# A fused text and token kernel: weight masking in rounds of its own, encoding between the turned blocks, token groups a batch later

**Trace summary.** One profiled execution on the slowest core, in us unless ns is written; L12 is line 12 of the kernel. 1 busy time (PEld: TensorE's weight loads), 2 busy tenths in 40 slices (PEclk: granted clock), 3 DMA queues, 4 the chain that ended last, 5 costly groups with the idle time before them and its releaser, 6 DMA issues.

```text
span 1031.2 us, 14744 instructions
## 1 busy us (share of the span) xinstructions
PE 947.7 (92%) x4658; PEld 466.2 (45%) x4658; DVE 693.9 (67%) x1549; ACT 455.6 (44%) x780; POOL 373.4 (36%) x492
## 2 busy tenths in 40 slices
PE   3393589999999999999999999999999999999998
PEld 2151344544544454445445444544545444444443
DVE  6979978676677668676766776586768454444432
ACT  3783453434444444444444444444434455354321
POOL 3899689750192048007401910570084000000000
PEclk9997599999999999999999999999999999999999
DMA  8750122223222333332222224233222233322512
GB/s 270 257 148 13 28 66 63 67 62 67 62 67 61 77 69 88 73 74 66 61 66 61 66 61 94 58 82 87 61 61 62 62 79 90 78 62 62 123 42 62
DMA packets 184548, 81.39 MB, mean 79 GB/s; under 512 B 171840, under 2 KB 175040, under 8 KB 184512
## 3 DMA queue, kind: packets, MB, share of 16 engines
q1 hardware_dynamic: 184512, 80.94, 32.2%
HBM read 18.00 MB, written 20.97 MB: 38 GB/s over the span
## 4 chain that ended last, share of the span: by engine, by line
PE 47%; DVE 21%; ACT 10%; issue 8%; POOL 6%; DMA 4%; SPq 2%; DVEq 0%; ACTq 0%; POOLq 0%
PE psB L418 8%; PE psB L420 8%; PE psB L419 8%; PE psA L402 6%; PE psA L404 6%; PE psA L403 6%; DVE s L819 4%; DMA h_rows_lo<-s_lo 3%; DVE hrow L965 3%; PE psT L437 3%; ACT z L610 3%; DVE prod L811 2%; DVE s_lo L826 2%; DVE prod L807 2%; SPq L276 1%
## 5 line engine op out<-in xcount | busy, mean ns | idle before, releaser
L402 PE MATMUL psA<-w_hi,s_hi 128*128 128x512 f16 x640 | 243.6, 381 | 1.9 <-DVE w_lo L789 1.8
L404 PE MATMUL psA<-w_hi,s_lo 128*128 128x512 f16 x640 | 243.2, 380 | 0.0
L403 PE MATMUL psA<-w_lo,s_hi 128*128 128x512 f16 x640 | 243.2, 380 | 0.0
L418 PE MATMUL psB<-w_hi,z_hi 128*128 128x512 f16 x624 | 237.7, 381 | 3.7 <-DVE w_lo L789 3.7
L419 PE MATMUL psB<-w_lo,z_hi 128*128 128x512 f16 x624 | 237.7, 381 | 0.0
L420 PE MATMUL psB<-w_hi,z_lo 128*128 128x512 f16 x624 | 237.7, 381 | 0.0
L580 ACT ACTIVATE s_hi<-s 128x256 f16<-128x256 f32 x160 | 66.3, 414 | 236.5 <-DVE s L819 235.1
L610 ACT ACTIVATE z<-hrow,row_mean 128x1024 f32<-128x1024 f32 x80 | 91.9, 1148 | 137.6 <-DVE row_mean L946 69.5
L1284 POOL TENSOR_TENSOR zg<-zp,ones 128x80 f32<-128x80 f32 x16 | 6.1, 384 | 352.9 <-PE psT L437 352.8
L953 DVE SCALAR_TENSOR_TENSOR hrow<-psB,ws,hrow 128x512 f32<-128x512 f32 x80 | 59.7, 746 | 84.0 <-PE psB L420 83.8
L826 DVE TENSOR_TENSOR s_lo<-s,s_hi 128x256 f16<-128x256 f32 x160 | 85.3, 537 | 29.4 <-ACT s_hi L580 29.4
(11 more groups left out here) (207 smaller groups left out, 1335.4 us busy)
## 6 DMA issues: line engine op xcount, KB each, us to landing
out<-hrow SPq DMA_DIRECT2D x39, 512.0 KB, 3.1
tok<-in_L_attn_weight SPq DMA_DIRECT2D x8, 512.0 KB, 6.6
tok<-in_L_ffn_w_ortho SPq DMA_DIRECT2D x6, 512.0 KB, 4.2
w_hi<-in_L_ffn_base_packed SPq DMA_DIRECT2D x1, 2048.0 KB, 10.7
s<-in_L_attn_mask SPq DMA_DIRECT2D x3, 512.0 KB, 7.6
z_parts<-in_L_attn_mask SPq DMA_DIRECT2D x3, 512.0 KB, 6.2
idx<-in_x_txt SPq DMA_DIRECT2D x8, 129.0 KB, 3.3
idx<-in_x_txt SPq DMA_DIRECT2D x8, 128.0 KB, 3.2
```

What stands on the lines that cost most here:

```text
L402: pe.matmul(psA[:, h, :], hi, wh, start=(k == 0), stop=False)
L403: pe.matmul(psA[:, h, :], hi, wl, start=False, stop=False)
L404: mm = pe.matmul(psA[:, h, :], lo, wh, start=False, stop=(k == KT - 1))
L418: pe.matmul(psB[:, h, :], z_cols[0][:, k, :], wh, start=(k == 0), stop=False)
```

**Old kernel.**

| what | value |
|---|---|
| median of 3 runs | 1034.75 us (1034.44 to 1037.29) |
| the profiled execution: its time / its span | 1032.88 us / 1031.2 us |
| TensorE busy | 947.7 us, 92% |
| VectorE busy | 693.9 us, 67% |
| ScalarE busy | 455.6 us, 44% |
| GpSimd busy | 373.4 us, 36% |

**Computes.**

```python
# text: 8 batches x 512 positions, codebook 64 x 1024
chars = codebook[idx]
hdc = 0.7 * chars * roll(chars_m1, 1) * roll(chars_m2, 2) + 0.3 * chars
h_txt = einsum("ts,bsd->btd", decay_matrix, hdc)          # DECAY = 0.95, rows sum to 1
# tokens: 8 channels x 128 heads x 1024 positions
h_tok = 2 * einsum("chn,hnl->chl", Cc, exp(dtA[:, :, None] * arange(1024))).real
h = concatenate([h_tok, h_txt], axis=1)                   # (8, 640, 1024)
w1 = weight * repeat32x32(any_nonzero(mask, 32x32 blocks))
h = h + layernorm(h) @ w1.T
w2 = (nibbles(packed) - 8) * scales + w_ortho
h = h + layernorm(h) @ w2.T
```

**Modification.** The prologue's rounds keep only the mask and the weight; the first half batch's encoding goes between the turned blocks, and the first tile's row work behind them. Six mask buffers replace three, and three pairs of mask and weight are loaded ahead of the token parameters, which are turned in the fourth round. Layer 1 of tile 1 is accumulated in `psB` and no longer waits for the first tile's residual. Token groups 0 to 5 are multiplied in the last tile of batches 1 to 6, group 6 at the start of the eighth batch's first tile, and group 7 at the end of its second tile.

```diff
-        MB = 3
+        MB = 6            # and LEAD = 3
...
         def group_of(g, j):
-            if isinstance(g, int) and g >= NB - 1:
-                return NB - 1 if (g, j) == (NB - 1, 1) else None
-            return g if j == 3 else None
+            if isinstance(g, int) and g == NB - 1 and j < 2:
+                return NB - 2 + j
+            return g - 1 if j == 3 and (not isinstance(g, int) or 0 < g < NB - 1) else None
...
-            load_w1(0)
+            for r in range(LEAD):
+                load_w1(r)
...
             def token_group(g):
                 pe.wait_ge(uy_ready, g + 1)
-                after(pe, tok_ready, 2 * g)
+                pe.wait_ge(tok_ready, 2 * g + 2)
...
-                if r == 0:
+                if r == LEAD:
                     turn_parameters()
-                if r < KT - 1:
-                    gather(0, r + 1, 0)
...
-            pe.wait_ge(lo_ready, KT)
-            turn_weights(0, lambda r: w1_nat[:, r, :], lambda m: None, lambda h, k: product1(0, h, k))
+            def encoded_product(h, k):
+                if h == 0:
+                    pe.wait_ge(hi_ready, k + 1)
+                    pe.wait_ge(lo_ready, k + 1)
+                product1(0, h, k, psA)
+            def next_gather(m):
+                if m < KT - 1:
+                    gather(0, m + 1, 0)
+            turn_weights(0, lambda r: w1_nat[:, r, :], lambda m: None, next_gather, encoded_product)
...
+                early, late = (isinstance(g, int) and (g, j) == (NB - 1, n) for n in range(2))
+                if early:
+                    token_group(group)
                 slot(0)
                 if first:
-                    layer1(0, 1, 1, 0)
+                    layer1(0, 1, 1, 0, psB)
...
-                if group is not None:
+                if group is not None and not early and not late:
                     token_group(group)
                 if second:
                     layer2(i - 1, 0, (z_hi, z_lo))
...
                 if second:
                     layer2(i - 1, 1, (z_hi, z_lo))
+                if late:
+                    token_group(group)
...
             # ScalarE, turning the first weight
             for m in range(2 * KT):
-                if m == 5:
-                    rows_high(0, 0, 0, 0, 0)
-                elif m == 8:
-                    ortho_square(0)
-                elif m == 11:
-                    std(0, 0, 0)
-                elif m == 13:
-                    ortho_square(1)
+                if m < KT - 1:
+                    gathered(m + 1)
+                if m < KT:
+                    high(m, 0, m, scanned, m)
+                elif m in (10, 13):
+                    ortho_square((m - 10) // 3)
                 weights_high_part(0, w1, m)
+            rows_high(0, 0, 0, 0, 0)
+            std(0, 0, 0)
...
             # VectorE, the rounds
+            mask_sum(1)
             for r in range(KT):
-                encode(0, r, 0, None, between_encoding(r))
+                dve.wait_ge(mask_spread, r + 1)
...
+                if r < KT - 2:
+                    mask_sum(r + 2)
...
-                low(r, 0, r)
...
+            encode(0, 0, 0, None)
             weight_scale(0)
...
             # VectorE, turning the first weight
             def between(m):
-                if m == 3:
+                if m < KT - 1:
+                    dve.wait_ge(scanned, m + 1)
+                    encode(0, m + 1, 0, None)
+                if m < KT:
+                    low(m, 0, m)
+                if m == 9:
                     one_hot(1, 1)
...
-                elif m == 7:
-                    rows_low(0, 0, 0)
-                elif m == 9:
-                    statistics(0, 0)
-                elif m == 13:
-                    normalise(0, 0, rowcoef[:, 0:1])
-                    residual(0, 0, 0)
...
             weights_low(0, w1, between)
+            rows_low(0, 0, 0)
+            statistics(0, 0)
+            normalise(0, 0, rowcoef[:, 0:1])
+            residual(0, 0, 0)
             residual(0, 0, 1)
```

More of the change, by code:

```diff
@@ L61, in fusion_kernel @@
     LA = 7
+    LEAD = 3
     assert D == 1024 and V == 64 and 2 * V == P and N == 64 and H == P
@@ L148, in fusion_kernel @@
         w2lo_i = w2[1][:, :, :].rearrange("p a b -> p (a b)").bitcast(I32)
-        MB = 3
-        mk = [s32[1][:, :, :].rearrange("p a b -> p (a b)").bitcast(I32),
-              z_parts[:, :, :].rearrange("p a b -> p (a b)").bitcast(I32),
-              w2[1][:, 0:2, :].rearrange("p a b -> p (a b)").bitcast(I32)]
+        MB = 6
+        mk = [w2[1][:, 2 * n:2 * n + 2, :].rearrange("p a b -> p (a b)").bitcast(I32) for n in range(4)] + \
+             [s32[1][:, :, :].rearrange("p a b -> p (a b)").bitcast(I32),
+              z_parts[:, :, :].rearrange("p a b -> p (a b)").bitcast(I32)]
         tok_heads = tok[:, :, :, :].rearrange("p b c (a h) -> p (b c) a h", a=2)
@@ L314, in _ @@
                          allow_slow_non_contiguous=True).then_inc(ld_sc, 16)
-            for r in range(1, KT):
+            for r in range(LEAD, KT):
                 load_w1(r)
@@ L395, in gather, with product1 @@
                           start=True, stop=True).then_inc(c0_done, 1)
-            def product1(j, h, k):
+            def product1(j, h, k, bank):
                 off = (j % 2) * P
@@ L401, in product1, with layer1 @@
                 wh, wl = (w[:, k, h * HD:(h + 1) * HD] for w in w1)
-                pe.matmul(psA[:, h, :], hi, wh, start=(k == 0), stop=False)
-                pe.matmul(psA[:, h, :], hi, wl, start=False, stop=False)
-                mm = pe.matmul(psA[:, h, :], lo, wh, start=False, stop=(k == KT - 1))
+                pe.matmul(bank[:, h, :], hi, wh, start=(k == 0), stop=False)
+                pe.matmul(bank[:, h, :], hi, wl, start=False, stop=False)
+                mm = pe.matmul(bank[:, h, :], lo, wh, start=False, stop=(k == KT - 1))
                 if k == KT - 1:
                     mm.then_inc(l1_done, 1)
-            def layer1(q, i, j, h):
-                after(pe, h1_ready, 2 * (i - 1) + h + 1)
+            def layer1(q, i, j, h, bank=psA):
+                if bank is psA:
+                    after(pe, h1_ready, 2 * (i - 1) + h + 1)
                 for k in range(KT):
@@ L413, in layer1 @@
                         pe.wait_ge(lo_ready, KT * q + k + 1)
-                    product1(j, h, k)
+                    product1(j, h, k, bank)
             def product2(h, k, z_cols):
@@ L441, in token_group, with turn_weights @@
                         mm.then_inc(kmm_done, 1)
-            def turn_weights(l, nat, before, product):
+            def turn_weights(l, nat, before, behind, product):
                 for m in range(2 * KT + 3):
@@ L454, in turn_weights @@
                         mm.then_inc(w_turned[l], 1)
+                        behind(m)
                     if m >= 3:
@@ L506, in _ @@
             pe.wait_ge(centred, KT)
-            pe.wait_ge(mask_read, KT)
             pe.wait_ge(tok_taken, 3)
             pe.wait_ge(sig_read, 1)
-            pe.wait_ge(lo_ready, KT)
-            turn_weights(0, lambda r: w1_nat[:, r, :], lambda m: None, lambda h, k: product1(0, h, k))
+            def encoded_product(h, k):
[7 more added lines that the diff above has]
+            turn_weights(0, lambda r: w1_nat[:, r, :], lambda m: None, next_gather, encoded_product)
             def before_w2(slot):
@@ L531, in tile @@
                 second = not (first or w2_turns)
+                group = group_of(g, j)
+                early, late = (isinstance(g, int) and (g, j) == (NB - 1, n) for n in range(2))
+                if early:
+                    token_group(group)
                 slot(0)
                 if first:
-                    layer1(0, 1, 1, 0)
+                    layer1(0, 1, 1, 0, psB)
                 elif second:
@@ L541, in tile @@
                 if first:
-                    layer1(0, 1, 1, 1)
+                    layer1(0, 1, 1, 1, psB)
                 elif second:
@@ L549, in tile @@
                     pe.wait_ge(z_turned, 32)
-                    turn_weights(1, w2_nat, before_w2(slot), lambda h, k: product2(h, k, (z_hi, z_lo)))
+                    turn_weights(1, w2_nat, before_w2(slot), lambda m: None, lambda h, k: product2(h, k, (z_hi, z_lo)))
                 else:
                     slot(2)
-                group = group_of(g, j)
-                if group is not None:
+                if group is not None and not early and not late:
                     token_group(group)
@@ L614, in std @@
                     .then_inc(std_ready[l], 1)
+            act.sem_inc(tok_ready, 2)
             act.wait_ge(cb_scaled, 1)
@@ L621, in _ @@
             gathered(0)
[L622 to L629, removed]
-            for r in range(KT):
-                high(r, 0, r, scanned, r)
-                if r < KT - 1:
-                    gathered(r + 1)
+            for r in range(KT):
+                if r == LEAD:
```

(32 more changed lines are left out.)

**Forecast.** The prediction took VectorE to bound the prologue and TensorE the steady part; 1034.75 before + 25 stall + 3 clock + 2 prologue = 1065 us, rounded; it predicted 1064 us, range 1050 to 1074.

**Outcome.** The kernel now needs 3.1% more time.

The changed kernel takes 1068.75 us (median of 4 runs, 1064.19 to 1070.99) against 1035.45 us before (4 runs, 1034.44 to 1037.29): a ratio of 1.0314, 95% interval 1.0276 to 1.0351. It is slower by some 33 us. The profiled execution is the shortest of its four, 1064.19 us with a span of 1062.5 us.

A forecast was written before the change was run, and what follows sets the result against it.

The forecast's parts named there:

- The stall of 25 us: Start of the eighth batch: TensorE stands about 25 us for group 6, GpSimd's 35.9 us less 11 of TensorE's work.
- Nothing gives it back, and group 7 does not stall: After the eighth batch's start: TensorE stays busy without a gap, so the 25 us remain; group 7 has two tiles.
- 3 us for the clock: TensorE's clock may fall as well, as it did before when TensorE was thinly busy; 3 us put on that.
- Turning begins 10 us earlier: Prologue: turning of the token parameters should begin some 10 us before the 51.8 us of the kernel before.
- The prologue ends 2 us later: Prologue: the next half batch's encoding, at 75.9 us before, comes about 2 us later, as VectorE keeps all its work.

**Why the prediction was right, and where it was not.**

**The main cause is that TensorE stood 22.2 us at the start of the eighth batch, waiting for GpSimd.** GpSimd has one set of buffers for a token group and starts a group only when the one before is multiplied. The change multiplied group 5 in the last tile of the seventh batch and group 6 one layer 2 later, with GpSimd's whole group in between. With the groups put back, and all else of the change kept, the kernel took 1044.98 us; with the new order of the groups alone in the old kernel it took 1060.40 us and had the same wait of 22.21 us. Against 1035.94 us of the kernel before these are 9.0 and 24.5 us, together 33.5, and the change as a whole cost 33.3, where the runs behind each median spread by 3 to 7 us.

- **The stall of 25 us: the mechanism as predicted, the size 2.8 us too high.** The forecast took 35.9 us for a group, as the last one had needed before, less 11 us of TensorE's work. The work was right, at 10.7 us. The group took 32.7 us (753.41 to 786.06). VectorE was busy for only 6.31 us of that time, and for 25.81 in the 35.9; that this made the group shorter is argued from the rows and not shown by a run.
- **Nothing gives it back, and group 7 does not stall: right.** TensorE was busy 20.00 of 20 us in both stretches from 800 to 840 us, and reached group 7 some 7 us after it was ready.
- **3 us for the clock: right in kind, too high.** The 32 matmuls behind the wait took 5.64 us and not 3.74, and in the whole stretch 1.3 us are left when the standing and the group owed are taken off (a wait of 0.45 us for the gather fell away). The granted clock was 0.65 and 0.75 in the two stretches of the stall and 1.00 before and behind. The Trainium skill says in "TensorE: Matmul & The Clock Gate", part 1, that the throttled clock is the default, and that activity releases it. The trace agrees there. Not every thin stretch is so: up to the turning the granted clock was 1.00 with TensorE busy for 11.15 of 42.43 us.
- **Turning begins 10 us earlier: right in the profiled execution, the shortest of its four.** It began at 42.43 us rather than 51.81. In the three other kernels with the new rounds it began at 44.4 to 46.1 us.
- **The prologue ends 2 us later: this step failed.** It was 7.1 us late at the next half batch's encoding, 9.5 at the first finished half tile, and 9.0 in the time of the kernel with the groups put back. The forecast saw that VectorE keeps its work, and took it to be as busy as before, from one stretch of 20 us in which it was busy throughout. Over the 51.81 us ahead of the turning it had been busy for 42.89. Up to the encoding the new kernel left it idle for 20.2 us and not 14.9: 12.3 against 8.9 ahead of the turning, where one wait for a mask is 2.9 us and the squares and centring on ScalarE end last, and 5.8 against 2.4 behind the turning, where it waits 2.9 us for the square pass, table load and root on ScalarE and 2.4 us for ScalarE to get through the second weight's squares. By these rows the rounds and the encodings had filled each other's waits; taken apart, each part waits for itself. That reading is argued, as no run put the encodings back into the rounds. Idle time makes 5.3 of the 7.1 us. The 2.4 us more up to the first finished half tile are busy time: VectorE's eight splits of the second half batch's encoding took 6.4 us rather than 4.1.
- **What the serial part behind the blocks costs was not what it looked like.** With the first tile's row work put back between the blocks the stage behind them fell from 9.93 to 2.56 us and the turning grew from 31.04 to 37.70. The rows need the transfer of the encoding's last piece, which landed at 70.9 us, so they cannot stand earlier. That kernel took 1041.13 us, 3.9 us less than with the groups alone put back, and still 5.2 us more than before. In the two profiled executions only 0.7 us of the gain lie between the start of the turning and the next half batch's encoding; 1.7 lie ahead, where the mask load landed that much earlier (24.1 and 25.8 us), and 3.0 behind, which no row here explains.

The wrong sizes pulled in opposite ways, some 4 us too much for the stall and its clock and 7 too little for the prologue, and so the forecast of 1064 us (its sum is 1065) came near the 1068.75 measured. That was in part luck.

Open: which part of the first stretch costs the 5.2 us that remain. In the new kernel's chain a mask load of 8.07 us ends at 22.1, behind the parameters' loads, and ScalarE's squares and centring end at 42.4. In all four kernels with the new rounds the turning began 20.3 us after that load landed, so a later landing moves all of it; no run changed the loads or the rounds alone. Nor was the use of the other banks for layer 1 of tile 1 run by itself; no wait in these traces points to it.

**What to carry to other kernels.**

Where one set of buffers passes between two engines, moving the consumer later also moves the producer's next start. Put down, for each pair of neighbouring uses, the consumer's own work between them against the producer's whole time; here 11 us stood against 33. One short pair at the end of a regular schedule is enough, and the busy shares (36% for GpSimd) don't show it.

Taking work of a busy engine apart into phases removes nothing by itself. If the phases had filled each other's waits, the sum of the idle time can grow, as here from 14.9 to 20.2 us, and a phase that starts earlier need not end earlier.

**What the runs showed of the hardware.**

GpSimd's speed followed VectorE's load. While TensorE stood, a group took 32.65 us with VectorE busy for 6.31 us of it; the next group took 36.44 us with VectorE busy for 27.77. With group 6 multiplied half a tile later that group took 34.78 us with VectorE busy for 20.33. The same instruction, on the timeline of GpSimd after, in group 6 and in group 7:

```profile
769.94 1.90 POOL L1305 TENSOR_TENSOR Ut<-U,zg 128x1024 f32<-128x1024 f32 x1
...
809.37 2.93 POOL L1305 TENSOR_TENSOR Ut<-U,zg 128x1024 f32<-128x1024 f32 x1
```

In the second case VectorE was at work with two operands of SBUF at that time, on the timeline of VectorE after:

```profile
809.32 1.23 DVE L968 SCALAR_TENSOR_TENSOR z_parts<-z,z_parts 128x1024 f16<-128x1024 f32 x1 [0.26 <-ACT z_parts L706]
```

The Trainium skill says in "SBUF — State Buffer", under "Who interferes with whom", that a VectorE instruction with both inputs in SBUF contends with GpSimd's reads. The trace agrees in direction, 2.93 us against 1.90 beside such an instruction of 1.23 us; no run here took the two apart.

The prologue also spreads from one execution to the next by when its loads land: in the profiled executions of the four kernels with the new order of the rounds the turning began at 42.4, 44.4, 44.9 and 46.1 us, and the mask load ahead of it had landed at 22.1, 24.1, 24.7 and 25.8.
